# Attention and mixture of experts on one core: order of transfers and masks, and a second home for the last score pairs

## The diff under test

Six edits, in four parts:

1. SP: `stack(b)` moves from slot 8b - 11 to slot 8b - 8 (`STACK`), so that in SP's list it stands behind the maxima of batch b - 2; that is from batch 3 on, since batch 2 has no maxima ahead. The input transfers of slots 9, 14, 30, 38, 46 and 54 move by one or three slots, so as to stay behind the stack.
2. POOL: a slot's mask is done before its deviation.
3. DVE: `take_low(b)` moves from slot 8b - 13 to slot 8b - 12, behind the maxima of that slot.
4. The end of attention: the three score banks become one tensor, and from pair 54 on (`FIRST_TWICE`, slot 65, once all maxima are taken) every even pair goes to `score_bank0` and `1`, every odd one to `st`. A pair then waits for the exponential two before it. In slots 65 to 72 PE runs `keep_warm(2)` into `score_bank2` behind each slot's work. For that `hid_bank` and `y_bank` swap banks, and a few waits go where the banks now need them.

```diff
-PROJECT_QK = -14
+PROJECT_QK, STACK = -14, -8
+FIRST_TWICE = LAST_S1 + 2 - S2 + (LAST_S1 - S2) % 2
...
-        hid_bank = [score_bank[0][:, :], score_bank[1][:, :]]
-        y_bank = [score_bank[2][:, :], st[:, 0, :], st[:, 1, :], o_bank[:, :]]
+        hid_bank = [score_bank[2], score_bank[0]]
+        y_bank = [score_bank[1], st[:, 0, :], st[:, 1, :], o_bank[:, :]]
...
+        def pair_banks(n):
+
+            return score_banks[:, 0:2, :] if n >= FIRST_TWICE and n % 2 == 0 else st
...
-                b = batch_at(slot, PROJECT_QK + 3)
-                if b is not None:
+                b = batch_at(slot, STACK)
+                if b is not None and b > 1:
                     stack(b)
-                if slot == 9:
+                if slot == 10:
...
-                if slot in (14, 30, 46, 54):
-                    load_rows((14, 30, 46, 54).index(slot))
-                if slot == 38:
+                if slot in (17, 33, 49, 57):
+                    load_rows((17, 33, 49, 57).index(slot))
+                if slot == 41:
...
-                b = batch_at(slot, PROJECT_OUT + 1)
-                if b is not None:
-                    first_deviation(b)
                 n = quad_at(slot + PV - S2 - 2)
                 if n is not None:
                     mask_probs(*n)
+                b = batch_at(slot, PROJECT_OUT + 1)
+                if b is not None:
+                    first_deviation(b)
...
-                b = batch_at(slot, PROJECT_QK + 1)
+                b = batch_at(slot, PROJECT_QK + 2)
                 if b is not None:
                     take_low(b)
...
-                if b or p:
-                    pe.wait_ge(exp_done, PAIRS * b + p)
+                n = PAIRS * b + p
+                if n == FIRST_TWICE:
+                    pe.wait_ge(maxima, B * JOBS)
+                elif n > FIRST_TWICE:
+                    pe.wait_ge(exp_done, n - 1)
+                elif n:
+                    pe.wait_ge(exp_done, n)
+                to = pair_banks(n)
...
+                else:
+                    pe.wait_ge(logits_copied, b)
...
+                if n == 1:
+                    pe.wait_ge(exp_done, B * PAIRS - 1)
...
+                if slot > LAST_S1 + 1 and slot < LAST_S2 - 1:
+                    keep_warm(2, hid_bank[0])
                 if slot == LAST_S2 - 1:
                     pe.wait_ge(w_lo_done, 1)
-                    pe.wait_ge(maxima, B * JOBS)
                     first_layer(0, 0)
```

More of the change, by code:

```diff
@@ L87, in sem @@
             return ctx.enter_context(nc.semaphore(name))
-        score_bank = [ctx.enter_context(nc.psum_tensor(f"score_bank{i}", [P, 512], F32)) for i in range(3)]
+        score_banks = ctx.enter_context(nc.psum_tensor("score_banks", [P, 3, 512], F32))
+        score_bank = [score_banks[:, i, :] for i in range(3)]
         st = ctx.enter_context(nc.psum_tensor("st", [P, 2, 512], F32))
@@ L445, in _ @@
             for slot in range(LAST_S2 + 2):
+                n = quad_at(slot + PV - S2 - 2)
+                if n is not None:
+                    mask_probs(*n)
                 b = batch_at(slot, PROJECT_OUT + 1)
@@ L448, in _ @@
                     first_deviation(b)
-                n = quad_at(slot + PV - S2 - 2)
-                if n is not None:
-                    mask_probs(*n)
             pool.wait_ge(gate_pad, 1)
@@ L479, in exponentials @@
                 nc.scalar.activation(probs[g][:, :, two, :].rearrange("p k j c -> p j k c"),
-                                     st[:, :, 0:3 * P].rearrange("p j (k c) -> p j k c", k=3), ACT.Exp, scale=SCALE).then_inc(exp_done, 1)
+                                     pair_banks(PAIRS * b + p)[:, :, 0:3 * P].rearrange("p j (k c) -> p j k c", k=3), ACT.Exp, scale=SCALE).then_inc(exp_done, 1)
             def take_top(b):
@@ L965, in _, with keep_warm @@
             mm = nc.tensor.matmul
-            def keep_warm(count):
+            def keep_warm(count, bank=o_bank[:, :]):
                 for _ in range(count):
-                    mm(o_bank[:, :], idle_rows[:, 0:P], idle_rows[:, :], start=True, stop=True)
+                    mm(bank, idle_rows[:, 0:P], idle_rows[:, :], start=True, stop=True)
             def project_qk(b):
@@ L1053, in turned_scores @@
                             at = kt * P + 64 * half
-                            last = mm(st[cols, r, kt * T:kt * P + T], k[rows, p, at:at + 64], q[rows, p, kt * P:T], start=b > 0 or kt == 0, stop=b > 0, skip_group_check=True)
+                            last = mm(to[cols, r, kt * T:kt * P + T], k[rows, p, at:at + 64], q[rows, p, kt * P:T], start=b > 0 or kt == 0, stop=b > 0, skip_group_check=True)
                 for kt in range(2):
@@ L1059, in turned_scores @@
                                 rows, cols = slice(64 * r, 64 * r + 64), slice(64 * half, 64 * half + 64)
-                                last = mm(st[cols, r, kt * T:kt * P + T], pick_max[rows, p, :], max_t[0][rows, kt * P:T], start=False, stop=True, skip_group_check=True)
+                                last = mm(to[cols, r, kt * T:kt * P + T], pick_max[rows, p, :], max_t[0][rows, kt * P:T], start=False, stop=True, skip_group_check=True)
                 last.then_inc(st_ready, 1)
@@ L1277, in _ @@
             unit(0, 4)
-            pe.wait_ge(logits_copied, B - 1)
             turn_attention(B - 1)
```

## What the kernel has to compute

```python
qkv = x @ w_qkv.T
q, k, v = jnp.split(qkv, 3, axis=-1)          # to 16 heads of 8
att = jnp.einsum('bhqd,bhkd->bhqk', q, k) * SCALE
att = jnp.where((j <= i) & (j >= i - 127), att, -inf)
att = jax.nn.softmax(att, axis=-1)
out = jnp.einsum('bhqk,bhkd->bhqd', att, v) @ w_out.T
x = layernorm(x + out)

probs = softmax(x @ router_w)                  # 8 experts
top_p, top_e = jax.lax.top_k(probs, 2)
y = sum over the two: top_p * (gelu(x @ w_in[e] + b_in[e]) @ w_out[e] + b_out[e])
x = layernorm(x + y)
```

## The kernel as it stood

| | us |
|---|---|
| median of 3 runs | 207.93 |
| lowest and highest run | 205.0, 209.8 |
| the profiled execution | 209.78 |
| its span, first to last instruction | 208.1 |
| PE busy, VectorE busy, ScalarE busy, POOL busy in it | 176.3, 158.6, 115.2, 84.2 |

### Its profile

One profiled execution on the slowest core, in us unless ns is written; L12 is line 12 of the kernel. 1 busy time (PEld: TensorE's weight loads), 2 busy tenths in 40 slices (PEclk: granted clock), 3 DMA queues, 4 the chain that ended last, 5 costly groups with the idle time before them and its releaser, 6 DMA issues. The chain is left out here.

```text
span 208.1 us, 6162 instructions
## 1 busy us (share of the span) xinstructions
PE 176.3 (85%) x2444; PEld 124.7 (60%) x2444; DVE 158.6 (76%) x468; ACT 115.2 (55%) x216; POOL 84.2 (40%) x157
## 2 busy tenths in 40 slices
PE   7688977597989989897897876897999979999960
PEld 3354554364656556565565543554998969999960
DVE  7986958259598797795968899607589868998883
ACT  5442076367676766774746566435555396474630
POOL 7940036335383643763735648326012302313003
PEclk9999999969999999999979997559999999999998
DMA  4489495826357366588000000000000001001011
GB/s 141 146 242 241 120 245 170 182 84 149 96 165 161 101 166 147 154 163 202 0 6 5 2 8 0 0 3 0 0 5 0 0 0 54 0 27 28 0 52 50
DMA packets 23127, 17.25 MB, mean 83 GB/s; under 512 B 1827, under 2 KB 21179, under 8 KB 23099
## 3 DMA queue, kind: packets, MB, share of 16 engines
q1 hardware_dynamic: 23099, 16.87, 31.8%
HBM read 9.35 MB, written 7.34 MB: 80 GB/s over the span
## 5 line engine op out<-in xcount | busy, mean ns | idle before, releaser
L479 ACT ACTIVATE probs<-st 128x768 f32<-128x768 f32 x64 | 52.0, 812 | 34.5 <-PE st L1054 31.3
L436 POOL TENSOR_SCALAR_AFFINE_SELECT probs<-probs 128x1024 f32<-128x1024 f32 x32 | 35.0, 1094 | 47.4 <-ACT probs L479 47.4
L706 DVE TENSOR_REDUCE max_parts<-score_bank 128x2 f32<-128x384 f32 x64 | 32.6, 550 | 6.5 <-PE score_bank L1034 6.3
L1054 PE MATMUL st<-stack 51*64 51x256 bf16 (+3 forms) x512 | 24.5, 269 | 11.8 <-ACT probs L479 6.9
L587 ACT ACTIVATE hid<-score_bank,b_in_sb 128x512 f32<-128x512 f32 x32 | 22.0, 687 | 21.2 <-PE score_bank L1156 21.2
L1054 PEld LDWEIGHTS st<-stack 51*64 51x64 bf16 (+1 forms) x512 | 9.6, 109 | 26.9 <-ACT probs L479 13.9
L1076 PE MATMUL o_bank<-probs,v 128*32 128x256 f32 x256 | 22.3, 423 | 3.1 <-POOL probs L438 3.1
L709 DVE TENSOR_REDUCE max_parts<-score_bank 128x4 f32<-128x512 f32 x32 | 20.5, 683 | 4.9 <-PE score_bank L1034 4.8
L1023 PE MATMUL score_bank<-edges,ident_bf 64*64 64x256 bf16 (+1 forms) x192 | 20.1, 308 | 4.2 <-DVE max_parts L706 2.5
L438 POOL TENSOR_SCALAR_AFFINE_SELECT probs<-probs 128x512 f32<-128x512 f32 x32 | 20.8, 649 | 0.0
L853 DVE SCALAR_TENSOR_TENSOR x_rows<-st,gate,x_rows 128x128 f32<-128x128 f32 x64 | 18.1, 343 | 2.4 <-PE st L1170 2.0
(11 more groups left out here) (131 smaller groups left out, 337.4 us busy)
## 6 DMA issues: line engine op xcount, KB each, us to landing
stack<-scratch SPq DMA_DIRECT2D x28, 192.0 KB, 3.9
scratch<-parts SPq DMA_DIRECT2D x16, 192.0 KB, 2.5
scratch<-parts SPq DMA_DIRECT2D x24, 128.0 KB, 2.2
x_rows<-x SPq DMA_DIRECT2D x4, 256.0 KB, 5.4
out<-y_sb SPq DMA_DIRECT2D x8, 128.0 KB, 1.8
x_t_sb<-x_t SPq DMA_DIRECT2D x3, 256.0 KB, 3.5
w_in_sb<-w_in SPq DMA_DIRECT2D x1, 512.0 KB, 6.4
w_out_sb<-w_out SPq DMA_DIRECT2D x1, 512.0 KB, 5.0
```

The costliest lines, as they stand in the source:

```text
L436: pool.affine_select(out=own, in_=own, compare_op=ALU.is_ge, fill=0.0, base=0, pattern=[[0, 2], [0, 4], [1, P]], channel_multiplier=-1).th ...
L479: nc.scalar.activation(probs[g][:, :, two, :].rearrange("p k j c -> p j k c"), st[:, :, 0:3 * P].rearrange("p j (k c) -> p j k c", k=3), A ...
L706: nc.vector.tensor_reduce(top[:, 1, r, pair:pair + 2], bank[:, 0:384].rearrange("p (h c) -> p h c", h=2), X_AXIS, ALU.max, negate=True).th ...
L1054: last = mm(st[cols, r, kt * T:kt * P + T], k[rows, p, at:at + 64], q[rows, p, kt * P:T], start=b > 0 or kt == 0, stop=b > 0, skip_group_c ...
```

## Measured

Change in run time: -4.7%.

| | us |
|---|---|
| after, median of 4 runs | 196.8 (196.5 to 197.1) |
| before, median of 4 runs | 208.63 (205.0 to 209.8) |
| ratio of the two | 0.953, 95% interval 0.941 to 0.965 |
| predicted | 199.9, range 196.3 to 206.0 |
| the profiled execution of after: time, span | 196.5, 194.8 |

The kernel is faster by 4.7%. In this and all later results a median is over all executions, while a ratio leaves out those that took over 1.5% longer than the fastest of the same kernel.

A forecast was written before the change was run, and what follows sets the result against it. PE was taken to bound steady attention and experts, a half-clock PE-ScalarE chain the end of attention. Terms 3.7 + 1.35 + 0.95 + 0.45 + 4.9 = 11.35 off 209.8 gave 198.4; 1.5 given back made 199.9, range 196.3 to 206.0.

The forecast's parts named there:

- Part 1: SP's transfers: maxima issued ahead of stacks remove PE's waits for their DMA at batches 1 and 5; 3.7 us, bounds 0 and 3.7.
- The 0.77: Batch 7's first pair: PE's wait for the maxima's DMA, 0.77 of four waits (4.5 us), forecast to stay.
- rival C: First scores of batches 3 to 7: stacks come late and the kernel is slower, 217.7 at 3 us beyond; chance 0.04.
- Part 2: Half-clock stretches at 42 to 46 and 102 to 108 partly go: 0.85 and 0.5, sum 1.35 us, bounds 0 and 3.4.
- The second stretch: PE's clock at 0.72 from 102 to 108 us, after waits of 1.07 and 0.9; 0.5 us taken as gain.
- Part 3: POOL masks ahead of deviations: one PE wait, 0.95 us, bounds 0 and 0.95; waits of 1.13 and 1.06 left to the tail.
- Part 4: VectorE's low parts a slot later: PE's waits for the maxima just behind them shrink by 0.45 us, bounds 0 and 2.0.
- Part 5: End of attention: two homes and idle products hold the clock, last quad 4.9 us earlier; bounds 5.9 and -1.7.
- The 1.5 given back: Whole kernel: 1.5 us added to 198.4 for half-clock stretches better runs lack and for growing waits for exponentials.
- A: Tail: the clock falls all the same because PE still waits for VectorE; 205.0 us, chance 0.13.
- B: Steady batches: waits only move among exponentials, maxima and PE, so only the tail gains; 204.9 us, chance 0.10.
- D: Maxima stay late, delayed by ScalarE's copy or the DMA's own latency; 202.2 us, chance 0.12.

## Looking back

### Why the prediction was right, point by point

The total was near, 199.9 against 196.8, and the direction right. The shares were not: the masks' term was far too small, and most of the tail's was put on the wrong edit. By the places in the traces, 6.45 was forecast ahead of slot 67 and 7.9 came; for the tail 4.9 was forecast and 5.4 came.

There is some luck in the range. Its lower end of 196.3 doesn't come out of its own words: the rest of the clock's bound, 2.05, and the tail's better bound, 1.0, give 195.35 off 198.4 and 196.85 off 199.9. The measured 196.8 is below the second.

**Part 1 held.** 3.7 was forecast with 0.85 of clock for the first wait. Undoing the order costs 4.8 in the median. Batch 1 gained 2.48 for the 2.44 of the wait, and batch 5 1.19 for its 1.07. The 2.98 from ScalarE's copy to the pair stood up: in the kernel without products PE waits for batch 7's maxima, the copy ended at 112.19 and the pair started at 115.20, 3.01 later. For batch 1 of after it was 3.13, with the pair's weight load 0.4 behind for it. The 0.77 there was to stay; it was covered, as the walk of part 5 said, by products. Without them it shows (0.80 in the kernel without products). The stacks were never late: rival C had nothing.

**Part 2 held for the first stretch.** The kernel with SP's old order has the wait of 2.31 and behind it 0.57, as before; without the wait the clock is 1.00. The batch behind it gained 1.31 where I had put 0.85. That the wait sets off the stretch is less sure, since two executions with SP's old order had a mean clock of 0.995. The second stretch I tied to the wait of 1.07 at batch 5. That isn't shown, and two traces speak against it: with SP's old order 0.93 of this wait was there, with the masks alone 0.48, and 102 to 108 was at 1.00 in both.

**Part 3 was mis-sized, and is the step that failed.** I wrote "one is 0.95 right there and a term of its own", bounds 0 and 0.95, for what the masks cost ahead of the tail; two more waits, 2.2, stood in the tail's term, so the masks were priced at 3.1 in all. Undone they cost 4.4 in the median. In the trace, with the half-clock stretch set aside, 2.3 of it is ahead of slot 67, more than twice my bound of 0.95, and 1.3 in the tail. I had counted waits with POOL's name in one trace. But PE reached some of those masks late, since it had waited for maxima before; with that wait gone, the mask is the next thing late. Two kernels show the turn: in before three such waits, 3.1 us, with SP's order alone four, 3.6 us. My own rule, to say what is late next when a stall goes, was kept for the stacks and not for the masks.

**Part 4 held in size, the digit by luck.** 0.45 forecast, 0.45 measured, by two medians from separate groups of runs, each kernel with a spread of 0.6. The 12.9 us of VectorE's wait were off the path, as argued. The mechanism came out in part: the waits of PE that I had named, for VectorE's L709, are gone (in the kernel with the low parts in their old slot they are 1.0 in five), but those I said would stay grew, from 1.7 there to 3.4 in after.

**Part 5: the number right, the cause mostly wrong.** The walk gave 16.7 from slot 67 to the last quad, the trace has 16.2. Of its 4.9, 2.2 were the two waits for masks, and the other 2.7 fell to the second home and the products, which are worth 1.0 in the median when undone. The tails, with the mean granted clock in them:

| kernel | from slot 67 to the last quad | clock there |
|---|---|---|
| before | 21.6 | 0.68 |
| order and low parts only | 21.8 | 0.69 |
| order only | 19.1 | 0.91 |
| masks only | 18.0 | 0.81 |
| all but home and products | 18.0 | 0.81 |
| all but the products | 17.7 | 0.81 |
| home and products only | 17.5 | 1.00 |
| all but the masks | 17.5 | 1.00 |
| all but the second home | 16.7 | 1.00 |
| all but the order; all but the low parts; after | 16.2 | 1.00 |
| after with one product | 15.8 | 1.00 |

Each row is one execution. The first three have the same edits in the tail, none, and differ by 2.7 with the clock. Half clock costs at most half its length, so of before's 21.6 up to 6.9 was clock. Two things can be read. With products in, the clock was at 1.00 in every trace, and there the masks are worth 1.3 in the tail. Without products it was below 1.00 in every trace, with the masks first or not (one execution without a trace, at a mean of 0.993, tells that it needn't fall): in the kernel without home and products no wait of PE for POOL is left, and the clock fell all the same. So the masks' place shortens the tail and doesn't hold the clock; the products do. How much of the tail's 5.4 falls to each depends on the clock of the execution that it is compared with, and isn't settled. The norm on VectorE that was to hold PE for 1.0 did so only without products (2.18, and 0.61 with one home); with them PE came later and found it done, and it took 0.81 instead of 1.60.

**The 1.5 given back** was for half-clock stretches that better runs of before lack, and for waits that grow. The first is real: the 37 executions of before in these runs go from 203.55 at a mean clock of 0.990 to 211.64 at 0.947. From 203.55 to the 196.9 and 197.1 of after's executions at 0.988 and 0.990 is about 6.5 us of schedule, and the other 5 of the medians' 11.8 is clock that after's four executions all had. But the medians lose these stretches whole, so no part was to be given back. The waits for exponentials did not grow. Without the 1.5 the sum stood at 198.4 for an execution that took 196.5: of the 1.9 that it lacks, 1.5 is ahead of slot 67 and 0.5 in the tail.

**The rivals.** A (clock at half in the tail) failed with the products in; without them the clock does fall, in all six traces. B failed: the batches went from 13.1 to 14.0 us each to 12.3 to 13.4. D failed at batch 1.

**The rule weighed in part 5.** That an idle product is bare work is half borne out: it costs 0.10 to 0.19. That the clock goes only after a long gap isn't. In the execution without home and products PE's longest wait between 113 and 124 us was 0.69, and from 123 to 129 the granted clock was 0.50 (1.2 GHz). The Trainium skill (TensorE: Matmul & The Clock Gate, "Why this matters for your kernels") names one long gap as what loses the clock; the measurement decides against it here.

### What to carry to other kernels

When two engines' lateness meets at one consumer, a wait list names only the later of them: before pricing an edit that removes one, look at what is done shortly before the same place, for that is the next wait, and the worth of removing it is not in the list. Undo each part singly and do each singly: here three parts alone give 1.0 to 1.5% each by the ratios, and two of them cost 4.4 and 4.8 us undone while the third costs 1.0; only both sets together show that a part can be worth more with the others in than alone. Before pricing anything in a single trace, look at its mean clock against other executions of the same kernel. And where idle products hold a clock, use the fewest that do: one did it for 196.0, two took 196.8, four 199.9, none 198.2.

### What the runs showed of the hardware

One kernel's time varies from execution to execution by 4%, and its mean clock with it: before, 203.55 at a mean granted clock of 0.990 to 211.64 at 0.947; with the masks alone, 201.23 at 0.983 to 204.02 at 0.968. The five kernels with the masks first, SP's new order and products in the tail (after, one home, low parts in their old slot, one product and four) each have executions within 0.8 us of each other, at 0.988 to 0.996. Here the changes that fill PE's waits also narrowed the spread of the times, and part of their gain in a median is that.

An operation on VectorE beside POOL's masks has no fixed time. The norm of two tiles took 1.60 in the tail of before and 0.81 in after; over its 16 instructions the median is 432 ns in after and 666 ns with the old masks:

```profile
L770 DVE TENSOR_SCALAR x_rows<-resid,moments,rstd x16: 333/432/668, 55.1 to 143.3; 128x128 f32<-128x128 f32 x16
```

```profile
L770 DVE TENSOR_SCALAR x_rows<-resid,moments,rstd x16: 341/666/1101, 55.1 to 148.4; 128x128 f32<-128x128 f32 x16
```

Before, in the tail, VectorE's norm of the earlier trace rows stood beside a mask of POOL:

```profile
127.11 1.09 POOL L436 TENSOR_SCALAR_AFFINE_SELECT probs<-probs 128x1024 f32<-128x1024 f32 x1
...
127.26 1.60 DVE L763 TENSOR_SCALAR x_rows<-resid,moments,rstd 128x128 f32<-128x128 f32 x2
...
128.15 0.63 POOL L438 TENSOR_SCALAR_AFFINE_SELECT probs<-probs 128x512 f32<-128x512 f32 x1
```

It ends at 128.86, 0.08 after the mask's second operation. Seven of the eight norms of two tiles in before end 0.08 to 0.09 after such a mask, however long they have run, 0.98 to 1.69; the eighth has no mask beside it and takes 0.60. In after two of the eight have no mask beside them and take 0.60, and the other six stand beside it for 0.5 to 1.1 us, take 0.81 to 1.10 and end 0.08 or 0.33 after it. So a norm that starts beside a mask doesn't end before it, and the eight take 6.9 us in place of 10.1. Whether this is another part of what the masks' place is worth, no run takes apart; it stays open, as does what sets off the single half-clock stretches in the steady batches.
